# A state-space stage as a three-sequence pipeline: chunk states by a scan, decay exponents from split running sums, the next projection spread among the decay products

**Profile.** One profiled execution on the slowest core, in us unless ns is written; L12 is line 12 of the kernel. 1 busy time (PEld: TensorE's weight loads), 2 busy tenths in 40 slices (PEclk: granted clock), 3 DMA queues, 4 the chain that ended last, 5 costly groups with the idle time before them and its releaser, 6 DMA issues.

```text
span 3277.1 us, 76335 instructions
## 1 busy us (share of the span) xinstructions
PE 2689.3 (82%) x25424; PEld 2108.7 (64%) x25425; DVE 2283.6 (70%) x6055; ACT 1637.3 (50%) x4206; POOL 615.0 (19%) x666
## 2 busy tenths in 40 slices
PE   3998898898989987979935988888888886897990
PEld 2777777777777776868833655555555554786880
DVE  2777677676766768855557787777777776885665
ACT  2777777776777775635522232223223223663550
POOL 0000000000000006755530000000000000774661
PEclk9999999999999997779977788788788776777995
DMA  5112121121121201122230000000000000112225
GB/s 142 47 40 50 44 52 46 42 49 41 40 50 44 49 19 56 47 59 83 78 107 27 1 1 2 1 2 2 1 2 2 2 1 2 45 48 68 84 79 160
DMA packets 139347, 140.58 MB, mean 43 GB/s; under 512 B 30412, under 2 KB 105425, under 8 KB 138864
## 3 DMA queue, kind: packets, MB, share of 16 engines
q1 hardware_dynamic: 122096, 101.80, 12.2%
q0 software_dynamic: 16896, 34.12, 3.1%
HBM read 45.98 MB, written 40.54 MB: 26 GB/s over the span
## 4 chain that ended last, share of the span: by engine, by line
PE 58%; DVE 14%; ACT 11%; issue 9%; DMA 3%; SPq 3%; DVEq 1%; POOL 0%; ACTq 0%; POOLq 0%
PE psum L1438 5%; PE psum L458 5%; PE psum L427 5%; PE psum L493 4%; PE psum L1499 3%; ACT probs L447 3%; PE psum L1138 3%; DVE neg_max L436 2%; PE psum L1112 2%; PE psum L1427 2%; PE psum L1428 2%; PE psum L1429 2%; PE psum L1113 2%; PE psum L1114 2%; SPq L413 2%
## 5 line engine op out<-in xcount | busy, mean ns | idle before, releaser
L447 ACT ACTIVATE probs<-psum,neg_max 128x512 f32<-128x512 f32 (+3 forms) x1024 | 539.7, 538 | 248.0 <-DVE neg_max L436 246.0
L436 DVE TENSOR_REDUCE neg_max<-psum 128x1 f32<-128x512 f32 (+3 forms) x1024 | 456.9, 482 | 54.6 <-PE psum L428 25.5
L427 PE MATMUL psum<-ls,qs 96*128 96x512 f32 (+3 forms) x1024 | 381.3, 397 | 115.9 <-ACT probs L447 103.9
L458 PE MATMUL psum<-ident,probs 128*128 128x128 f32 x2560 | 428.3, 283 | 2.8 <-ACT probs L447 0.8
L427 PEld LDWEIGHTS psum<-ls,qs 96*128 96x128 f32 x1024 | 197.9, 193 | 220.8 <-ACT probs L447 162.3
L477 DVE COPY probs_t<-psum 128x512 f32<-128x512 f32 (+1 forms) x384 | 230.2, 599 | 150.2 <-PE psum L458 143.1
L325 POOL TENSOR_TENSOR rstd<-var_eps,half_neg 128x4 f32<-128x4 f32 x32 | 34.2, 1070 | 1515.4 <-DVE var_eps L321 1515.4
L1251 POOL DMA_INDIRECT y_tok<-yb,xb x272 | 267.3, 983 | 211.0 <-issue 117.1
L458 PEld LDWEIGHTS psum<-ident,probs 128*128 128x128 f32 x2560 | 273.8, 144 | 26.3 <-ACT probs_t L473 10.1
L915 POOL DMA_INDIRECT x_slot<-pay,pos_i x256 | 255.0, 996 | 94.0 <-issue 74.8
L428 PE MATMUL psum<-causal_r,ident_r 128*128 128x128 f32 x1024 | 235.3, 242 | 0.0
(11 more groups left out here) (293 smaller groups left out, 6611.7 us busy)
## 6 DMA issues: line engine op xcount, KB each, us to landing
qs<-q_h SPq DMA_DIRECT2D x512, 64.0 KB, 2.0
xb<-x_slot SPq DMA_DIRECT2D x272, 66.0 KB, 1.8
qs<-q_l SPq DMA_DIRECT2D x256, 64.0 KB, 2.0
y<-y_tok SPq DMA_DIRECT2D x32, 512.0 KB, 3.7
y_tok<-yb,xb POOLq DMA_INDIRECT x272
x_sb<-in_x SPq DMA_DIRECT2D x16, 256.0 KB, 5.5
x_slot<-pay,pos_i POOLq DMA_INDIRECT x256, 2.3
out<-x_sb SPq DMA_DIRECT2D x16, 256.0 KB, 2.9
```

The lines of the kernel that those rows point to most:

```text
L427: pe.matmul(o[:, at:at + n], q, ls[par][0:3 * LD, 0:n], start=(at == 0), stop=False, skip_group_check=True)
L436: last = dve.tensor_reduce(neg_max[:, par, h, qt:qt + 1], bank[u % 3][:, at:at + (qt + 1) * P], AX.X, ALU.max, negate=True)
L447: last = act.activation(probs[:, u % 3, c], bank[u % 3][:, c], ACT.Exp, bias=neg_max[:, par, h, qt:qt + 1], accum_out=row_sum[:, par, h, q ...
L458: last = pe.transpose(bank[3 + u % 2][:, c:c + P], probs[:, u % 3, c:c + P], ident[:, :])
```

**Starting point.**

| | us |
|---|---|
| median of 3 runs | 3277.95 (3269.86 to 3290.09) |
| the profiled execution | 3278.81 |
| its span | 3277.1 |
| TensorE busy (82%) | 2689.3 |
| VectorE busy (70%) | 2283.6 |
| ScalarE busy (50%) | 1637.3 |
| GpSimd busy (19%) | 615.0 |

**Computes.**

```python
z, xBC, dt = split(u @ in_proj_w.T)              # 256, 512, 32 columns
dt = softplus(dt + dt_bias); A = -exp(A_log)     # 32 heads of 8 channels
xBC = silu(conv_b + sum(xp[:, k:k+l] * conv_w[:, k] for k in range(4)))
x, B, C = split(xBC)                             # 256, 128, 128
# chunks of 32 tokens; A_cs = cumsum(A * dt) inside a chunk
Y_diag = einsum('bclhn,bcshn,bhcls,bcshp->bclhp', C, B, exp(segsum(A*dt)), x*dt)
states = einsum('bclhn,bhcl,bclhp->bchpn', B, exp(A_cs[..., -1:] - A_cs), x*dt)
# states carried from chunk to chunk, each time multiplied by exp(sum of A*dt)
Y_off = einsum('bclhn,bchpn,bhcl->bclhp', C, states_before_chunk, exp(A_cs))
y = layernorm(Y_diag + Y_off) * ln_w * silu(z)
x_residual += y @ out_proj_w.T
```

**Patch.** Only the state-space stage and where its tiles lie in SBUF.

- **States.** All 15 chunk products go out in four groups (`fills`), ScalarE copies them into `state`, laid out channel, head, chunk, and VectorE runs eight `tensor_tensor_scan` over head and chunk (`scan`). The products from the state (`from_state`) read it with steps.
- **Decay exponents.** `rows` makes the running sums twice, transposed (`cum_t`) and per token (`cum_hi`, `cum_lo`), split in halves; `diff` makes a head group's exponents with three fp32r products, one of which also puts a large negative number where the mask is. `a_cum`, `a_row` and the masks of `cb` are gone. `decay` is a ring of four head groups.
- **Pipeline.** `batch(b)` on TensorE holds half of the projection of b + 1 spread among the exponents of b, the other half behind the gate's projection, the y transposes and the output of b - 1, and the layer norm's transposes of b + 2. The gate's projection stands behind the decay products. VectorE gates y without the reciprocal deviation, which is applied with the output's addition; `ln_w` is folded into `w_out` once.
- **Engines.** The xn step goes from VectorE to ScalarE (`norm`), the dt polynomial and `x_dec` from VectorE to GpSimd; the fold and the low halves of the weights likewise, before the stage.

```diff
...
+D_RING = 4
+FAR = 2.0 ** 100
...
-        state = sb("state", [P, NC, DI])
+        state = sb("state", [P, HP, NH, NC])
...
-        decay = sb("decay", [P, QT, CT, SG, CH])
+        decay = sb("decay", [P, D_RING, QT, CT, CH])
+        x_dt = sb("x_dt", [P, QT, DI])
...
-            def add_states(b, ch):
-                t, c = divmod(ch, CT)
-                rows = slice(c * CH, (c + 1) * CH)
-                if ch >= 2:
-                    pe.wait_ge(s["st_add"], b * (NC - 1) + ch - 1)
-                pe.matmul(bank[4 + ch % 2][:, 0:DI], b_tok[rows, t, :], x_dec[rows, t, :], start=True,
-                          stop=True).then_inc(s["st_mm"], 1)
...
+            def sums(b):
+                pe.wait_ge(s["a_done"], b + 1)
+                pe.wait_ge(s["act_x"], b * XB + 2)
+                for c in range(CT):
+                    last = pe.matmul(bank[5][:, :].rearrange("p (t c h) -> p c t h", t=QT, c=CT)[:, c, :, :],
+                                     in_chunk[:, c, :], a_tok[:, :, :], start=True, stop=True)
+                last.then_inc(s["tot_mm"], 1)
+                pe.matmul(bank[4][:, 0:P], later[:, :], flat_t(a_tok), start=True, stop=True)
+                pe.matmul(bank[4][:, P:2 * P], until[:, :], flat_t(a_tok), start=True, stop=True).then_inc(s["dec_mm"], 1)
...
+            def rows(b, par, left):
+                if has_before(b):
+                    pe.wait_ge(s["y_sum"], b * 2)
+                for t in range(QT):
+                    last = pe.matmul(bank[2][0:NH, t * P:(t + 1) * P], a_tok[:, t, :], until[:, :], start=True, stop=True)
+                last.then_inc(s["cumt_mm"], 1)
+                for c in range(CT):
+                    for j in range(CT):
+                        last = pe.matmul(bank[3][j * CH:(j + 1) * CH, c * QT * SG:(c + 1) * QT * SG],
+                                         until[:, c * CH:(c + 1) * CH],
+                                         a_tok[:, :, :].rearrange("p t (g j) -> p t g j", j=CT)[:, :, :, j],
+                                         start=True, stop=True)
+                if left:
+                    last = dt_proj(b + 1, 1 - par)
+                last.then_inc(s["row_mm"], 1)
...
+            def diff(b, g):
+                if g == 0:
+                    pe.wait_ge(s["xdt_done"], b + 1)
+                    pe.wait_ge(s["row_lo"], b + 1)
+                    pe.wait_ge(s["cumt_lo"], b + 1)
+                if g >= 2:
+                    pe.wait_ge(s["diff_exp"], b * SG + g - 1)
+                o = bank[g % 2][:, :]
+                since = [t[:, :, :, :].rearrange("p c t g -> p t c g")[:, :, :, g:g + 1].to_broadcast([P, QT, CT, CH])
+                         for t in (cum_hi, cum_lo)]
+                pe.matmul(o, sel[:, g, :], cum_t[:, :], start=True, stop=False)
+                pe.matmul(o, neg_id[:, :], since[0], start=False, stop=False)
+                pe.matmul(o, neg_id[:, :], since[1], start=False, stop=True).then_inc(s["diff_mm"], 1)
+            def fills(b, r):
+                if r == 0:
+                    pe.wait_ge(s["b_done"], b + 1)
+                    pe.wait_ge(s["cb_done"], b + 1)
+                    pe.wait_ge(s["xdec_done"], b + 1)
+                else:
+                    pe.wait_ge(s["fill_out"], b * FILLS + 2 * r)
+                half, pair = divmod(r, 2)
+                for i, k in ((0, 0), (0, 1), (1, 0), (1, 1)) if r < QT - 1 else ((0, 0), (1, 0), (0, 1)):
+                    t, c = 2 * half + i, 2 * pair + k
+                    rows = slice(c * CH, (c + 1) * CH)
+                    last = pe.matmul(bank[6 + k][:, i * DI:(i + 1) * DI], b_tok[rows, t, :], x_dec[rows, t, :],
                                      start=True, stop=True)
+                    if i or (t * CT + c == NC - 1 - CT and k):
+                        last.then_inc(s["fill_mm"], 1)
...
+            def from_state(b):
+                pe.wait_ge(s["z_done"], b * 2 + 2)
+                pe.wait_ge(s["scanned"], b + 1)
+                into = state[:, :, :, :].rearrange("p x h c -> p h x c")
+                for ch in range(NC):
+                    t, c = divmod(ch, CT)
+                    o = bank[t // 2][c * CH:(c + 1) * CH, (t % 2) * DI:(t % 2 + 1) * DI]
+                    if ch:
+                        last = pe.matmul(o.rearrange("p (h x) -> p h x", x=HP), x_t[:, 3, ch * CH:(ch + 1) * CH],
+                                         into[:, :, :, ch - 1], start=True, stop=True)
+                    else:
+                        pe.matmul(o, zero[:, :], x_dec[:, 0, :], start=True, stop=True)
+                last.then_inc(s["yo_mm"], 1)
+            def batch(b, par, left):
+                sums(b)
+                turns(b)
+                rows(b, par, left)
+                b_and_c(b)
+                for g in range(SG):
+                    diff(b, g)
+                    if 2 <= g < 2 + QT:
+                        fills(b, g - 2)
+                    if left:
+                        if g == 0:
+                            pe.wait_ge(s["e_done"], b * 2 + 2)
+                        if g == TAPS:
+                            pe.wait_ge(s["tot_done"], b + 1)
+                        in_proj(b + 1, 1 - par, g // TAPS, g % TAPS)
+                    if g >= 2:
+                        in_chunks(b, g - 2)
+                    if g == 6 and has_before(b):
+                        pe.wait_ge(s["fill_out"], b * FILLS + FILLS)
+                        y_turn(b - 1)
+                in_chunks(b, SG - 2)
+                if has_before(b):
+                    out_proj(b - 1)
+                in_chunks(b, SG - 1)
+                gate(b, par)
+                if left:
+                    if not has_before(b):
+                        pe.wait_ge(s["fill_out"], FILLS)
+                    for back in range(TAPS):
+                        in_proj(b + 1, 1 - par, 2, back)
+                    if has_before(b):
+                        pe.wait_ge(s["x_done"], ph * SEQS + b)
+                    for back in range(TAPS):
+                        in_proj(b + 1, 1 - par, 3, back)
+                from_state(b)
+                if left > 1:
+                    pe.wait_ge(s["act_x"], (b + 1) * XB + 3)
+                    ln_turn_wide(b + 2)
...
+            def mix(b, g):
+                if g == 0:
+                    dve.wait_ge(s["cb_done"], b + 1)
+                dve.wait_ge(s["diff_exp"], b * SG + g + 1)
+                m = decay[:, g % D_RING, :, :, :].rearrange("p t c l -> p (t c l)")
+                dve.tensor_tensor(m, m, cb[:, :], ALU.mult).then_inc(s["mix_done"], 1)
+            def scan(b, part):
+                if part == 0:
+                    dve.wait_ge(s["fill_out"], b * FILLS + FILLS)
+                    dve.wait_ge(s["tot_done"], b + 1)
+                for x in range(2 * part, 2 * part + 2):
+                    line = state[:, x, :, :].rearrange("p h c -> p (h c)")
+                    last = dve.tensor_tensor_scan(line, e_tot[:, :, :].rearrange("p h c -> p (h c)"), line, 0.0, ALU.mult,
+                                                  ALU.add)
+                if part == HP // 2 - 1:
+                    last.then_inc(s["scanned"], 1)
...
+            def batch(b, par, left):
+                scale_x(b)
+                cumt_low(b)
+                cum_low(b)
+                if left:
+                    dt_in(b + 1)
+                spread_x(b)
+                if has_before(b):
+                    y_moments(b - 1)
+                if left:
+                    dt_inverse(b + 1)
+                mix(b, 0)
+                mix(b, 1)
+                if has_before(b):
+                    y_gate(b - 1)
+                mix(b, 2)
+                if left > 1:
+                    ln_stats_vector(dve, SEQS + b + 2, b + 2)
+                mix(b, 3)
+                mix(b, 4)
+                mix(b, 5)
+                scan(b, 0)
+                scan(b, 1)
+                mix(b, 6)
+                scan(b, 2)
+                mix(b, 7)
+                scan(b, 3)
+                if left > 1:
+                    shift_vector(b + 2)
+                if has_before(b):
+                    out_add(b - 1)
+                y_join(b)
+                if left > 1:
+                    ln_lo_wide(b + 2, par)
...
+            def fill_out(b, k):
+                act.wait_ge(s["fill_mm"], b * FILLS + k + 1)
+                if k == 0 and has_before(b):
+                    act.wait_ge(s["yo_mm"], b)
+                n = 2 if k < FILLS - 1 else 1
+                half, c = divmod(k, CT)
+                act.activation(state[:, :, :, :].rearrange("p x h (t c) -> p t h x c", c=CT)[:, 2 * half:2 * half + n, :, :, c],
+                               bank[6 + k % 2][:, 0:n * DI].rearrange("p (t h x) -> p t h x", t=n, x=HP),
+                               ACT.Copy).then_inc(s["fill_out"], 1)
...
+            def batch(b, par, left):
+                sums(b)
+                copies(b)
+                spread_x(b)
```

(45 more changed lines are left out.)

681 lines of the change are left out of this document (349 added, 332 removed).

**Effect.** Change in run time: -6.3%.

The changed kernel takes 3071.27 us, median of 8 runs (3067.8 to 3082.31), beside 3277.77 (3269.86 to 3290.09) for the kernel before: ratio 0.9372, 95% interval 0.9354 to 0.939. The profiled execution has a span of 3070.6, before 3277.1. That is faster, 79 us above the likeliest 2992 and just inside the range.

What follows compares the result with a forecast made beforehand. The stage was taken as bound by alternation between VectorE and TensorE, neither full. Path 42.6 + GpSimd/VectorE 1.8 + clock 0.6 gave 45 us a period; 16 x 45 + 23 = 743, saving 287: 2992 us, range 2920 to 3075.

Steps and rivals of the forecast that it cites:

- Head of the period: TensorE's transposes, sums, turns, rows, dt, C times B and B turned, before the decay exponents: 7.7 us.
- The stall of 2.2: TensorE's wait ahead of decay exponent 2 for ScalarE's exponential of group 0: 2.2 us a period.
- The scan at 1.2: One VectorE scan of 512 elements taken as two passes, 1.2 us; scans cost 1.6 us at the last decay products.
- Clean overlap: Rival: a scan costs 0.65 us, GpSimd and VectorE never meet; period 41.0 us, 2928 us in all; chance 0.20.
- Groups 2 to 5 at 2.8 each: TensorE's path through decay groups 2 to 5: 0.7 + 1.0 + 0.7 + 0.4 = 2.8 us each.
- From the state 2.8: TensorE's products from the state, at the end of the period's path: 2.8 us.
- GpSimd and VectorE, 1.8 in the tail: Behind the state copies, half of eight two-input VectorE instructions meet a 0.45 us GpSimd operation: 1.8 us a period.
- the rival in which it becomes the bound: Rival: GpSimd's dt chain sets the period, 22 + 16c, from a step price c of 1.44 us; chance 0.08.
- Clock 0.6: Idle spells on TensorE bring the low clock back for a few microseconds: 0.6 us a period on average.
- Fixed part 23: Stage time beyond 16 periods: 25 us before, first and last sequence shorter, 12 us of drain; together 23 us.
- What bound the kernel before: Stage's alternation: VectorE idles, TensorE crawls serially, then TensorE waits for VectorE's work, 47.9 us per sequence in all.
- TensorE stays slow: Rival: strided state products take 5.6 us, copies 0.5 more each, 3045 us; or clock stays 0.82, 3090 us; chance 0.22.

Runs made afterwards that it cites:

- e7: Changed kernel with each scan replaced by a plain multiply, so states are not carried from chunk to chunk: 3024.43 us, one run.
- e4: Changed kernel with VectorE's mixes 6 and 7 each one scan earlier and the next shift ahead of all scans: 3051.86 us.
- e3: Changed kernel with the state laid out head, chunk, channel, so products and copies run over 32 bytes and the scan takes the step: 3030.99 us.
- e6: Changed kernel with x_dec moved from GpSimd back to VectorE, ahead of its eight spreading copies: 3073.36 us.
- e2: Changed kernel with eight products that nobody reads put on TensorE in the wait ahead of decay exponent 2: 3047.25 us.
- e12: Kernel before, with a_cum cut to 512 of 4096 elements and 1 of 16 row copies from the second sequence on: 3286.46 us, one run.
- e9: Changed kernel with the projection not spread among the decay exponents; all 48 products follow the gate's projection in one piece: 3183.13 us.
- e1: Changed kernel with ScalarE's exponentials of groups 0 and 1 moved ahead of its spreading copies: 3148.1 us.
- e5: As e1, but dt's exponential also goes ahead of ScalarE's spreading copies, and VectorE's mix 0 ahead of the dt inverse: 3059.8 us.
- e10: Changed kernel with e3, e4 and the projection's three-by-three steps moved to earlier decay exponents, none behind exponent 2: 3017.97 us.
- e11: Changed kernel with e2, e3 and e4 together, the projection staying in its place: 3009.78 us.

**Why the prediction was right and wrong.**

The direction, the order of size and the outline of the mechanism (one period by TensorE's path, with one wait for an exponential and one for the mixes) were right. The likeliest time was not, and two of the signs named for "right" did not come: the period is 48.3 and not 43 to 47, and the clock is at 0.50 for 17 us in four sequences. The sum, step by step:

- *Head of the period* 7.7: measured 7.8. *The stall of 2.2*: measured 2.08. Right.
- *The scan at 1.2*, from two passes: 1.214. Right, and the size of what it costs TensorE as well, 1.6 us (e7). Where it costs them was too simple: with the waits for the mixes gone, the period at full clock stays 46.0 (e4). Clean overlap, which needed 0.65, is out.
- *Groups 2 to 5 at 2.8 each*: 3.2 each at full clock (2234.69 to 2237.90). Mis-sized by 1.6 in all. State products (1.0 taken, 2235.95 to 2237.01) and decay products (0.4, 0.39) were right; the exponent's three and the projection's three take 0.87 and 0.89, not 0.7, as the first product after a change of kind starts 0.33 ahead of the next and not 0.23. I had used the spacing of a long uniform row.
- *From the state 2.8*: 4.3. Mis-sized by 1.5. I had scaled a low-clock row of the old layout, and even that not by enough: without long steps these products take 1.9 (e3), so the steps cost 2.4. A record grows by 1.82, as ScalarE's strided copy does (1.84), but the stretch by 4.3/1.9 = 2.2, since records overlap. The rival had the steps in, at 5.6 for these and 0.5 for each copy; the copies cost exactly that.
- *GpSimd and VectorE, 1.8 in the tail*: zero. The pair does shut each other out (e6), but the polynomial ended at 2187.18, the pow behind it at 2188.2, and the first scan began at 2194.9, so nothing met in the tail. The chain took 11.1 us (2176.04 to 2187.18) for 8.8 taken, its operations 0.45 alone as taken, and the rival in which it becomes the bound was never near.
- *Clock 0.6*: 2.5. This is the step that failed in kind too: I priced a spell at "a few microseconds"; measured, it lasts 17 us with TensorE fully busy, and comes in every second sequence for the first eight. By e2 it hangs on the very stall that the path had in it. Terms: 45 - 1.8 - 0.6 + 2.5 + 1.5 + 1.6 = 48.2, measured 48.3.
- *Fixed part 23*: 813 - 16 x 48.3 = 40. Prologue 28.3 in place of 25, drain 14.3 for 12, the first sequence 48.1 and so not 3 shorter, the last one 43.3 in place of the 36.8 that the longer period less 11.5 would leave (17 us of it at the low clock), and the 14 in between 0.2 longer each by their own count. So 53 us of the stage's 70 are the period, 17 the ends.
- *What bound the kernel before*: VectorE's a_row and a_cum "while TensorE waits". With both cut short nothing was gained, and VectorE waited for TensorE's output product (e12). The removal of this work had no term of its own in the sum, so the time doesn't hang on it.

Of the rivals, "TensorE stays slow" is where the time came out, by neither of its two ways in full: the products from the state at 4.3 and not 5.6, the clock at 0.92 and not 0.82. It had 0.22, and the forecast 0.50; the balance should have been nearer even, since both of its causes acted and I had counted them as alternatives to the forecast rather than terms of it.

Where the gain comes from, by experiment: low clock fell by 241 us, worth up to 120 of the 206.5; e9 shows that the spread projection is worth 112 in the changed kernel, by its trace mostly by way of the clock. The parts tried in the kernel before bring 40 (carry) and nothing (a_cum), in one run each. What remains open: how the other 95 us divide among reordering, scan and the shorter VectorE list, and what exactly begins a spell. That filling the gap ends the spells was shown; why only every second sequence has one, and what sets a spell's length, was not found.

**What to carry to other kernels.**

When a pipeline takes out a serial stretch, look for the one short gap that is left on TensorE: its price is less its length than the half-clock spell behind it, here 7.2 us for a wait of 2.1. Filling it, even with idle products, brought 24 us here, and the next sequence's work spread among the exponents 112. Taking a wait away at one place is no gain by itself: in e1, e4 and e5 another one came up behind it, so look at the period at full clock before the change is called one. When a tensor is laid out for a new instruction, price the others that touch it: here the scan did not care about its step, and the engine that reads and the engine that writes the tensor did.

**What was not expected of the hardware.**

- After the 2.08 us wait the clock fell when TensorE was busy again, and stayed at 1.2 GHz through fully busy windows (2184 to 2187 above, 3.00 of 3.00 us), for 17 us by the trace's record.
- In e3, e10 and e11 TensorE stood still for 1.9 to 2.4 us at each of the loop's five jumps back, beside a transfer of the instruction queue.
- A 256-column product from the state takes 694 ns a record with a step of 2048 bytes and 381 with 32 bytes in a row, and all 15 of them 4.3 and 1.9 us; ScalarE's 512-element write 1096 and 596; VectorE's scan 1214 with 4 bytes from element to element and 1238 with 32.
- One VectorE copy of 32x256 elements took 1979 ns in place of 288 while GpSimd's 1024-element multiply ran.
- GpSimd's arithmetic over 128 elements takes 0.45 us for two tensors and 0.30 for a scalar when alone, and up to 0.77 and 0.71 beside VectorE.
